# First edge stage by rows: half of the products moved ahead of the transposes of the maxima, four one-hot passes moved, loops of eight groups instead of four

**Profile.** The page is one execution under the profiler, slowest core; times in us unless marked ns, Lnnn a source line. Parts: engine busy times, 40 slices in busy tenths (PEclk is TensorE's granted clock), DMA queues, the critical chain, the costliest instruction groups (busy, mean ns, idle before and its releaser), DMA issues. The chain is left out here.

```text
span 6987.4 us, 145368 instructions
## 1 busy us (share of the span) xinstructions
PE 5239.1 (75%) x25669; PEld 4157.0 (59%) x25671; DVE 4996.9 (72%) x16299; ACT 3796.2 (54%) x11067; POOL 3912.8 (56%) x4602
## 2 busy tenths in 40 slices
PE   7466666666666666799989777777878777866499
PEld 5345454555455452599965566666666666654398
DVE  5677777777777777433346788898888888978622
ACT  4344444444444444433321688888888888864133
POOL 4576666666666664100011677777777777754122
PEclk9677777777777776799999899999999999987699
DMA  5444444444444445311135788888888888865211
GB/s 147 111 127 117 115 116 115 117 120 113 118 116 120 117 115 180 110 54 54 54 107 186 262 288 287 288 287 288 286 288 286 289 286 289 287 217 188 76 54 47
DMA packets 625037, 1191.88 MB, mean 171 GB/s; under 512 B 109668, under 2 KB 336856, under 8 KB 624438
## 3 DMA queue, kind: packets, MB, share of 16 engines
q0 software_dynamic: 235392, 727.07, 34.1%
q1 hardware_dynamic: 283524, 310.13, 14.5%
q10 hardware_dynamic: 105778, 151.69, 6.8%
HBM read 1051.00 MB, written 137.48 MB: 170 GB/s over the span
## 5 line engine op out<-in xcount | busy, mean ns | idle before, releaser
L710 POOL DMA_INDIRECT e_R<-hq_d,e_idx x1664 | 1626.9, 978 | 788.5 <-issue 488.9
L1790 POOL DMA_INDIRECT h_R<-qv_d,h_idx x1856 | 1757.3, 947 | 555.1 <-issue 524.8
L1841 PE MATMUL h_pA<-h_R,h_OH 128*128 128x256 f32 x3712 | 1025.2, 438 | 491.5 <-ACT h_OH L1890 394.6
L797 PE MATMUL e_pA<-e_R,e_W 128*128 x3712 | 1313.6, 530 | 33.2 <-issue 18.9
L1841 PEld LDWEIGHTS h_pA<-h_R,h_OH 128*128 128x128 f32 x3712 | 800.7, 221 | 714.8 <-ACT h_OH L1890 396.4
L797 PEld LDWEIGHTS e_pA<-e_R,e_W 128*128 128x128 f32 x3712 | 1005.6, 278 | 268.1 <-issue 51.8
L1826 PE MATMUL h_pK<-h_kt,h_OHT 128*128 128x256 f32 x3712 | 849.6, 381 | 21.7 <-DMA h_kt<-k_d 13.3
L1826 PEld LDWEIGHTS h_pK<-h_kt,h_OHT 128*128 128x128 f32 x3712 | 704.3, 191 | 129.5 <-DVE h_prod L1918 20.4
L1890 ACT ACTIVATE h_OH<-h_OH,h_ssum,h_minus 128x128 f32<-128x128 f32 x1856 | 739.5, 480 | 7.8
L1918 DVE TENSOR_TENSOR h_prod<-h_pK,h_R 128x1024 f32<-128x1024 f32 x464 | 561.9, 1220 | 237.5 <-DMA h_R<-qv_d,h_idx 220.4
L827 ACT ACTIVATE e_W<-e_OH,e_w 128x128 f32<-128x128 bf16 x1856 | 567.3, 388 | 7.5
(11 more groups left out here) (343 smaller groups left out, 8994.5 us busy)
## 6 DMA issues: line engine op xcount, KB each, us to landing
h_kt<-k_d SPq DMA_DIRECT2D x928, 128.0 KB
e_drow<-drow_d ACTq DMA_DIRECT2D x232, 256.0 KB
h_drow<-drow_d SPq DMA_DIRECT2D x232, 256.0 KB, 5.8
h_R<-qv_d,h_idx POOLq DMA_INDIRECT x1856, 5.0
e_R<-hq_d,e_idx POOLq DMA_INDIRECT x1664
x_d<-f_x SPq DMA_DIRECT2D x98, 256.0 KB, 3.1
gxrow<-x_d SPq DMA_DIRECT2D x98, 256.0 KB, 2.6
qv_d<-p_qvk ACTq DMA_DIRECT2D x98, 256.0 KB, 2.1
```

The source lines that it names most:

```text
L710: g.indirect_dma_start(R[:, r, j, :], None, s.hq_d[:, :], bass.IndirectOffsetOnAxis(ap=idx[:, cycle, r, j:j + 1], axis=0)).then_inc(m_g[k] ...
L797: last = pe.matmul(pA[:, u % 2, half, n % 2, :], W[:, u % 2, n * CH + j, :], R[:, ds(slots[n], 1), j, 0:D], start=j == 0, stop=j == CH - 1)
L1790: g.indirect_dma_start(R[:, r, n // CH, n % CH, :], None, s.qv_d[:, :], bass.IndirectOffsetOnAxis(ap=idx[:, k, r, n:n + 1], axis=0)).then_ ...
L1841: last = pe.matmul(pA[:, n // 2, n % 2, :], OH[:, u % 2, n * CH + j, :], R[:, u % DEEP, n, j, D:], start=j == 0, stop=j == CH - 1)
```

**Starting point.**

- median of three runs: 6988.35 us
- profiled execution, its own time: 6989.18 us
- its span in the profile: 6987.4 us
- VectorE busy between 1000 and 1500 us (first edges): 374.71 us
- TensorE busy there: 328.38 us
- ScalarE busy there: 237.52 us
- GpSimd busy there: 336.15 us
- TensorE's granted clock there, as a share of full speed: 0.75

**Computes.**

```python
h = x @ Wv + bv
q = h @ wq + bq
k = h @ wk + bk
e = q[src] + k[dst]
c = jnp.where(e > 0, e, NEG_SLOPE * e)
m = jax.ops.segment_max(c, dst, num_segments=n)
ex = jnp.exp(c - m[dst])
s = jax.ops.segment_sum(ex, dst, num_segments=n)
attn = ex / s[dst]
msg = h[src] * attn[:, None]
out = jax.ops.segment_sum(msg, dst, num_segments=n)
```

**Modification.** RING goes from 4 to 8, so each engine's loop of `edges0` holds eight groups. On TensorE the first half of the products (eight of sixteen) is issued ahead of the transposes of the next group's maxima instead of behind them. On VectorE the copy of the destinations, the reading of the tile numbers and four of the eight column passes of `e_OH` are issued ahead of `maxima`, with the two waits that they need written in front of them.

```diff
-RING = 4
+RING = 8
...
                     totals(i, u)
+                    sums(i, u, 0, slots)
                     if left != 0:
                         turn_maxima(*after(i, u, RING))
-                    sums(i, u, 0, slots)
                     sums(i, u, 1, slots)
...
-                    tiles = []
+                    if ahead:
+                        copy_destinations(*ahead)
+                    tiles = unpack_tiles(v, s, b - 1) if past else []
 
                     def fill(gap):
-                        if past and gap == 0:
-
-                            tiles.extend(unpack_tiles(v, s, b - 1))
                         if following and gap < 3:
                             shifts(*following, base, gap)
-                        if ahead and gap == 3:
-                            copy_destinations(*ahead)
                         if ahead and gap == 4:
                             select_rows(*ahead)
 
+                    if ahead:
+
+                        v.wait_ge(m_W, COLS * (b + 1))
+                        v.wait_ge(m_l, b + 1)
+                        select_columns(*ahead, range(COLS - GROUP))
                     maxima(i, u, base, fill)
                     base = base + LINKS_M
-                    if ahead:
-                        select_columns(*ahead, range(COLS - GROUP))
```

**Predicted.** VectorE was taken to set the first edge stage's pace: 6988 us, plus 81 lost in groups, minus 126 (105 from loop turns, 21 behind them), gives 6943 us. It predicted 6945 us, 8 chances in 10 for 6835 to 7085.

**Outcome.** The kernel now needs 1.1% more time.

The changed kernel takes 7065.19 us (median of four runs, 7062.23 to 7066.40) against 6987.86 us in the runs beside it: 1.011 times the time before, 95% interval 1.0093 to 1.0128, so 77 us slower. Its profiled execution took 7062.23 us, with a span of 7060.4 us.

The account below looks back on a forecast made before the run.

Parts of the forecast that it names:

- The loops: First edge stage: loops of eight halve the 58 loop turns, taking 29 x 3.6 = 105 us off VectorE's chain.
- what VectorE waited for: VectorE's 1.15 us stop ahead of the maxima, in most groups, was taken as waiting for TensorE's transposed maxima.
- the prediction's sum: 6988 us, plus 81 us lost in groups, minus 126 us from loop turns and groups behind them: 6943 us.
- 21 us won in 29 groups: Behind a loop turn the products fit into VectorE's stop, so the 0.74 us of passes are won: 21 us.
- half of the products: TensorE's eight products ahead of the transposes: h near 2.4 us, between 1.86 and 2.83; the other 203 groups lose 81 us.
- the hope: TensorE works unbroken with half as many long stops behind loop turns, so somewhat more work runs at the higher clock.
- the passes: Four column passes of 0.74 us on VectorE now run inside its stop ahead of the maxima.
- the delay behind the transposes: 0.4 us for TensorE's transposes, then 0.70 us until VectorE goes on with the maxima.
- the way from scan to maxima in the kernel before: VectorE was taken to go on with the maxima 2.98 us after the scan's start.
- The other side named: Half of the products runs mostly at the low clock, h 3.2 us; groups lose 244 us, kernel 7106 us; slower: 0.36.

**Why the prediction was wrong.**

The forecast was 6945 us, 43 us faster; the kernel took 7065.19 us, 77 us slower.

**The main cause.** The new order lengthens the way from VectorE's scan to its maxima from 3.03 to 4.34 us in each group (means, both with loops of eight), on two engines at once. On TensorE, eight products now run in front of the transposes that VectorE needs. On VectorE, a stop of 1.4 us, in which two words with tile numbers are read into registers, now lies ahead of the four passes and of the maxima. Either alone holds the maxima at 4 us or more (4.36 and 4.05 us). With TensorE's order alone the kernel took 280 us more than with loops of eight alone, with VectorE's alone 132 us more, and with both 201 us more. That is less than their sum because the two run side by side, and less than TensorE's order alone because the moved passes shorten the way from the maxima to the next scan by 0.37 us in each group, or 86 us in 232. The loops of eight took 1.78% off by themselves, 124 us of 6988; 201 less 124 is the measured loss of 77 us.

**The loops: right.** The prediction took 105 us off for half of the loop turns, at 3.6 us each. With the loop length alone changed the kernel took 6855.58 us, 121 us less. The Trainium skill (Runtime: NRT & Kernel Launch, Instruction fetch mechanics) says that a taken branch to a page outside the instruction memory's window stalls until the page is fetched; the trace agrees in that VectorE stands 3.0 to 4.0 us on average behind a turn in the eight kernels, 3.6 us with bodies of four groups and 3.8 us with bodies of eight and nothing else changed. That a fetch causes it, no run here shows.

**The step that failed: what VectorE waited for.** The prediction took the 1.15 us in front of the maxima for a wait on the transposes, as the profile named it, and let the four passes run inside it. But in the group that the prediction read, the transposes had started 1.14 us before VectorE went on, and where VectorE really waited for them it went on 0.50 us behind their start. The same view put the same stop to "issue" in 28 more groups, 39.8 us in all. The stop was VectorE reading tile numbers into registers: in that group the trace has the reading from 1496.7 to 1498.1 us, and VectorE goes on at 1498.24; with loops of eight and nothing else changed but the words read twice, the stop grew by 1.19 us and the kernel by 275 us. The change moved the reading along with the passes, to their front, so the passes did not fill the stop but queued up behind it. With VectorE's new order alone the maxima came 4.05 us behind the scan, although the transposes had been started 2.2 us earlier; the prediction's sum has no such chain at all. Behind a loop turn, where it let the passes fit into the stop and counted 21 us won in 29 groups, the maxima came 4.01 us behind the scan instead of 3.07 us, on this chain alone.

**Mis-sized, and the largest error in the sum: half of the products.** The prediction reckoned with 2.4 us for the eight products ahead of the transposes, hoping for more of the upper clock from the steadier work of TensorE. In the groups that don't stand behind a loop turn they took 3.20 us, which is 0.8 x 203 = 162 us more. The granted clock between 1000 and 1500 us was 0.77, after 0.75 before, so the hope had little in it. The 2.83 us that the prediction had from the trace of before was no better a figure: it is a mean of both halves of the products, and the first half, which the change moves ahead, took 3.38 us there and the second 2.47 us.

**Mis-sized: the passes and the delay behind the transposes.** Of the 0.74 us of passes only some 0.4 us were won per group: 0.22 us between the maxima's end and the next scan (stops behind loop turns left out), and 0.18 us within the maxima, where the copy of the destinations had stood. With the passes gone from there, VectorE stands 29.7/104 = 0.29 us ahead of the merge's first accumulation, where it hardly stood before. In return the prediction gave 1.1 us from the transposes' start to the maxima, where it was 0.60 us behind no loop turn; the 0.5 us too much stood in for the reading that was overlooked.

**How the errors add up.** An estimate from these means, starting from the prediction's sum of 6943 us, 45 us faster: the products add 162 us, the passes 79 and the groups behind loop turns 27; the shorter delay takes off 101, the loops 16 more than expected, and the way from scan to maxima in the kernel before 24, as it was 3.10 us in the mean and not the 2.98 us of the one group read. That makes 82 us slower, and 77 us were measured. The errors from the wrongly read stop nearly cancel, which is luck; the products alone turn the forecast over.

**The other side named.** The prediction's way to a slower kernel was that the first half of the products runs mostly at the low clock, takes 3.2 us and holds the maxima, for 7106 us. The 3.2 us came true to the digit, and in 41 of 93 groups between 1000 and 2000 us the eight products took over 3.5 us (3.77 us was measured at a granted clock of 0.50, 1.99 us at 1.00). That the time stayed 41 us below is due to the errors above, not to the products. It was half of the cause; VectorE's own chain, the other half, is not in it.

**The passes alone gain nothing.** With the reading put back behind the passes and TensorE's order undone, the kernel still took 6909.72 us, 54 us more than with the loops alone. The groups' means say where: the maxima come 0.53 us later behind the scan, as the passes cover only a part of the reading, and 0.08 us are won within the maxima and 0.24 us behind them, which leaves 0.53 - 0.32 = 0.21 us per group, or 49 us in 232. The reading isn't covered further because it takes 1.4 us and begins with the first pass, and the passes and the reduction of the totals, which run beside it, last 0.83 us.

**What to carry to other kernels.**

Before filling a stop with work, find out what ends it: if the engine named as releaser had been done for longer than it takes where the wait is real, look in the program for register loads between the two instructions and ask the trace for their lines, since busy times and timelines leave them out. Reading the releaser's start and the waiter's start in the timeline, group by group, shows it. Before moving a part of a group of instructions, size that part by its own place in the trace: here the mean of all products was 2.83 us for eight, and the eight that were moved took 3.2 us in the changed kernel and 3.5 us with TensorE's order alone. And work put in front of another engine's short answer delays the pacing engine once that answer lies on its chain: those 3.5 us moved the maxima back by 1.3 us in the mean, since TensorE's idle time ahead of the transposes and VectorE's reading took in the rest.

**What the runs showed of the hardware that was not expected.**

Two register loads and their unpacking took 1.4 us of VectorE's sequencer, and a second pair added 1.19 us, some 0.6 us for each word. The waits show none of it but "issue" or a wrongly named engine; the loads stand in the trace under their line, each at 297 to 320 ns in the kernel before. The Trainium skill (DMA: Bandwidth & Descriptors, Latency and other measured facts) gives about 600 ns as the floor of a `tensor_load`; here that fits the whole step for one word, the unpacking included, while the record of the load itself is half as long.

The same reading stopped VectorE for 1.40 us ahead of four passes, and for 0.79 us right behind the passes and the reduction that follows them. The Trainium skill (Advanced Engine Details and Errata, Sequencer Loop) says that other engine instructions can be read and queued while the sequencer works on a control instruction. The trace agrees in part: the passes written ahead of the reading ran on during it, but the instruction written behind it started only after its last record (1498.1 and 1498.24 us in the kernel before, 1524.7 and 1524.87 us with the reading behind the passes).
